# Mixture-of-experts routing: another order of the routing steps, the scatters and the shared expert

**Trace summary.** One profiled execution on the slowest core, in us unless ns is written; L12 is line 12 of the kernel. 1 busy time (PEld: TensorE's weight loads), 2 busy tenths in 40 slices (PEclk: granted clock), 3 DMA queues, 4 the chain that ended last, 5 costly groups with the idle time before them and its releaser, 6 DMA issues. The chain is left out here.

```text
span 760.5 us, 11248 instructions
## 1 busy us (share of the span) xinstructions
PE 501.5 (66%) x3597; PEld 350.7 (46%) x3597; DVE 473.2 (62%) x1134; ACT 287.9 (38%) x572; POOL 265.3 (35%) x319
## 2 busy tenths in 40 slices
PE   2299687788287797896994575347868788590006
PEld 2165576664154466896994234112433333240006
DVE  1283799884377636342443878477768772576984
ACT  1124200001584441453553101114657477167544
POOL 1510244453166417475453213632223201007700
PEclk9555999899597999898997767556999899695558
DMA  6590000000343301314113400222222200000001
GB/s 159 126 138 1 1 0 0 0 0 2 102 142 92 111 11 52 114 54 119 34 33 117 74 0 0 81 67 77 66 80 67 74 3 4 0 1 0 0 0 55
DMA packets 47119, 39.14 MB, mean 51 GB/s; under 512 B 5894, under 2 KB 41930, under 8 KB 47066
## 3 DMA queue, kind: packets, MB, share of 16 engines
q1 hardware_dynamic: 44058, 33.14, 16.2%
q0 software_dynamic: 3008, 5.34, 2.2%
HBM read 24.68 MB, written 12.53 MB: 49 GB/s over the span
## 5 line engine op out<-in xcount | busy, mean ns | idle before, releaser
L1932 DVE TENSOR_REDUCE neg_max<-PS 128x4 f32<-128x1024 f32 x64 | 76.5, 1222 | 27.1 <-PE PS L1600 26.3
L1789 ACT ACTIVATE pt<-PS 128x1024 f32<-128x1024 f32 x64 | 65.5, 1024 | 47.8 <-PE PS L1625 47.6
L1026 ACT ACTIVATE hid<-PS,b1T 128x128 f32<-128x128 f32 x184 | 52.4, 368 | 67.2 <-PE PS L869 66.3
L488 POOL TENSOR_TENSOR qs<-state,qT 128x1024 f32<-128x1024 f32 x16 | 38.0, 2388 | 89.0 <-DVE state L1108 72.3
L595 POOL DMA_INDIRECT y_dram<-hid,xs x46 | 44.1, 958 | 44.0 <-DVE hid L1311 39.5
L1108 DVE TENSOR_TENSOR_SCAN state<-rhoT,upd 128x256 f32<-128x256 f32 x64 | 54.8, 916 | 1.2
L869 PE MATMUL PS<-hid 128*128 128x128 f32 x368 | 52.4, 288 | 0.3
L674 PE MATMUL PS<-wo_rep,qs 128*128 128x128 f32 x256 | 38.0, 319 | 19.2 <-POOL qs L488 19.2
L877 PE MATMUL PS<-w2a,hid 128*128 x368 | 49.9, 280 | 0.6 <-ACT hid L1026 0.6
L869 PEld LDWEIGHTS PS<-hid 128*128 128x128 f32 x368 | 47.7, 203 | 0.8 <-DVE hid L1302 0.7
L674 PEld LDWEIGHTS PS<-wo_rep,qs 128*128 128x128 f32 x256 | 36.6, 232 | 22.3 <-issue 22.3
(11 more groups left out here) (341 smaller groups left out, 1186.6 us busy)
## 6 DMA issues: line engine op xcount, KB each, us to landing
max_bc<-max_dram SPq DMA_DIRECT2D x8, 512.0 KB, 4.0
xs_dram<-pad_rows SPq DMA_DIRECT2D x4, 774.0 KB, 13.4
parts_dram<-qk_parts SPq DMA_DIRECT2D x8, 384.0 KB, 3.2
w2a<-in_L_ffn_We SPq DMA_DIRECT2D x8, 256.0 KB, 5.5
w1a<-in_L_ffn_We SPq DMA_DIRECT2D x1, 2048.0 KB, 9.1
y_tok<-y_dram SPq DMA_DIRECT2D x4, 512.0 KB, 5.5
xs<-xs_dram SPq DMA_DIRECT2D x2, 774.0 KB, 7.3
q_st<-parts_dram SPq DMA_DIRECT2D x16, 96.0 KB
```

Of the source, the lines that this page charges most:

```text
L488: pool.tensor_tensor(qs[g][:], state[g][:], qT[:, ds(b * T, T)].unsqueeze(1).broadcast_to([P, HALF, T]), ALU.mult).then_inc(s1[f"qs{g}"], 1)
L1026: act.activation(hid2[i % 2][:, k, :], PS[:, i % 2, ts(k, P)], ACT.Silu, bias=b1T[:, ds(now + k, 1)]).then_inc(s3["t_hid"], 1)
L1789: act.activation(pt[n % NPB][:], PS[:, 4:6, :].rearrange("p h (n t) -> p h n t", t=T), ACT.Exp).then_inc(s5["exp_ready"], 1)
L1932: dve.tensor_reduce(neg_max[:, :, :, g].rearrange("p n h -> p h n"), PS[:, ts(f % 2, HG), :].rearrange("p h (n t) -> p h n t", t=T), axis= ...
```

**Old kernel.**

- time, median of 3 runs: 761.66 us (758.89 to 763.28)
- the profiled execution's own time: 762.29 us
- its span: 760.5 us
- mean granted TensorE clock: 0.803
- TensorE matmul busy: 501.5 us (66%)
- VectorE busy: 473.2 us (62%)
- ScalarE busy: 287.9 us (38%)
- GpSimd busy: 265.3 us (35%)
- scatters (L568) on GpSimd, 32: 31.5 us busy
- tile outputs (L595) on GpSimd, 46: 44.1 us busy

**Task.**

```python
def _L0_ffn_ref(x, Wr1, br1, Wr2, br2, Ws1, bs1, Ws2, bs2, We1, be1, We2, be2):
    E = 8
    K = 2
    ...
    xf = x.reshape(-1, Cc)
    logits = jax.nn.relu(xf @ Wr1 + br1) @ Wr2 + br2
    gates = jax.nn.softmax(logits, axis=-1)
    tg, ti = jax.lax.top_k(gates, K)
    tg = jax.nn.softmax(tg / K, axis=-1)
    out = jax.nn.silu(xf @ Ws1 + bs1) @ Ws2 + bs2
    for e in range(E):
        h = jax.nn.silu(xf @ We1[e] + be1[e]) @ We2[e] + be2[e]
        w = jnp.sum(tg * (ti == e), axis=-1)
        out = out + w[:, None] * h
    return out.reshape(Bb, Tt, Cc)
...
x = x + _L0_attn_ref(_layernorm(x, axis=-1), ...)
x = x + _L0_xattn_ref(_layernorm(x, axis=-1), ctx_1024, ctx_1024, ...)
x = x + _L0_ffn_ref(_layernorm(x, axis=-1), ...)
x = x + _L1_attn_ref(_layernorm(x, axis=-1), ...)
x = x + _L1_xattn_ref(_layernorm(x, axis=-1), ctx_1024, ctx_1024, ...)
x = x + _L1_ffn_ref(_layernorm(x, axis=-1), ...)
```

**Patch.** The order of the work is changed in four places, and nothing that is computed. On VectorE `logits_top(0)` moves ahead of the last `scale_add`, `choose(0)` ahead of the normalised rows of the last chunk, `positions(0)` ahead of the addition of the shared expert's first chunk, and the additions of chunks 1 to 3 behind `positions(1)`. On TensorE `ranks(0)` moves from behind `down(0)` to a place behind `route_in(2)`, `route_out(3)` ahead of `up(1)`, and `ranks(1)` ahead of `up(3)`; the counts are written to other columns of banks 6 and 5 in place of bank 7, and `ranks` and `down(1)` wait for other steps of the router. On ScalarE `silu(0)` moves ahead of `turned_x(2)` and `gate_exp(1)` ahead of `silu(2)`. On GpSimd the small constants `prio` are set earlier, ten scatters of the second group are issued ahead of the first tile's output, and the other six behind the outputs of tiles 1, 3, 5, 7, 9 and 11.

```diff
--- before.py
+++ after.py
@@ -85,7 +85,7 @@
         max_dram = nc.dram_tensor("max_dram", [R, T], F32).ap()
         NEG = -1e30
         TOK, NUM = (0, 1), (6, 5)
-        LOGIT, DOWN = (6, 5), (4, 6)
+        LOGIT, RANK, DOWN = (6, 5), (6, 5), (4, 6)
         V_STEP = 13
         SBANK = (2, 3, 4, 7)
 
@@ -546,15 +546,15 @@
                     pool.memset(r1T[i][NR:, :], 1.0).then_inc(s3["ones_ready"], 1)
                 pool.wait_ge(s3["ones_ready"], 2)
                 root(4)
+                for e in range(E):
+                    pool.memset(prio[:, e:e + 1], float(E - e)).then_inc(s3["prio_set"], 1)
+                pool.wait_ge(s3["prio_set"], E)
                 ln_pool(pool, s3, 1)
                 root(5)
                 root(6)
                 root(7)
                 ln_pool(pool, s3, 2)
                 ln_pool(pool, s3, 3)
-                for e in range(E):
-                    pool.memset(prio[:, e:e + 1], float(E - e)).then_inc(s3["prio_set"], 1)
-                pool.wait_ge(s3["prio_set"], E)
                 xr_bits = xr.bitcast(I32)
                 ids = [0]
 
@@ -583,7 +583,7 @@
                 pool.wait_ge(s3["xs_stored"], 16 * TPC)
                 for m in range(2 * NN):
                     scatter(0, m)
-                for m in range(4):
+                for m in range(10):
                     scatter(1, m)
                 for i in range(NTI):
                     pool.wait_ge(s3["y_ready"], i + 1)
@@ -593,8 +593,8 @@
                         pool.sem_inc(reused, 1)
                     rows = xs[:].bitcast(U32)[:, i, D:D + 1]
                     pool.indirect_dma_start(y_dram[:, :], bass.IndirectOffsetOnAxis(rows, 0), y_buf[i % NY][:], None).then_inc(s3[f"y_out{i % NY}"], 16)
-                    if i % 3 and i < 18:
-                        scatter(1, 4 + 2 * (i // 3) + i % 3 - 1)
+                    if i % 2 and i < 12:
+                        scatter(1, 10 + i // 2)
             @block.tensor
             def _(pe):
 
@@ -792,7 +792,7 @@
                     else:
                         pe.wait_ge(s3["r1_ready"], NCH)
                         if c:
-                            pe.wait_ge(s3["route"], 2)
+                            pe.wait_ge(s3["route"], POS_STEP[0] - 3)
                     pe.wait_ge(s3["hid_ready"], IC * c + IC)
                     for j in range(TPC):
                         for k in range(IC):
@@ -802,15 +802,12 @@
 
 
                 def ranks(g):
-                    if g:
-                        pe.wait_ge(s3["route"], TILE_STEP * (g - 1) + 27)
-                    else:
+                    if g == 0:
                         pe.wait_ge(s3["consts"], 3)
-                        pe.wait_ge(s3["xnT_ready"], NCH)
                     pe.wait_ge(s3["route"], TILE_STEP * g + HOT_STEP)
                     flat = hot[:].rearrange("p n e -> p (n e)")
-                    pe.matmul(PS[:, 7, 0:NN * E], tri[:], flat, start=True, stop=True)
-                    pe.matmul(PS[:, 7, NN * E:2 * NN * E], ones_sq[:], flat, start=True, stop=True).then_inc(s3["rank_ps"], 1)
+                    pe.matmul(PS[:, RANK[g], 2 * P:2 * P + NN * E], tri[:], flat, start=True, stop=True)
+                    pe.matmul(PS[:, RANK[g], 3 * P:3 * P + NN * E], ones_sq[:], flat, start=True, stop=True).then_inc(s3["rank_ps"], 1)
 
                 turn_num(B - 2)
                 turn_x(0)
@@ -826,17 +823,17 @@
                 up(0)
                 turn_x(2)
                 route_in(2)
+                ranks(0)
                 turn_x(3)
                 route_out(2)
                 route_in(3)
+                route_out(3)
                 up(1)
-                route_out(3)
                 down(0)
-                ranks(0)
                 up(2)
                 down(1)
+                ranks(1)
                 up(3)
-                ranks(1)
                 down(2)
                 down(3)
                 for c in range(NCH):
@@ -1006,14 +1003,14 @@
                 squares(B - 1)
                 routed(1)
                 gate_exp(0)
+                silu(0)
                 turned_x(2)
                 routed(2)
                 turned_x(3)
-                silu(0)
                 routed(3)
                 silu(1)
+                gate_exp(1)
                 silu(2)
-                gate_exp(1)
                 silu(3)
                 act.wait_ge(s3["route"], TILE_STEP * NR_G)
                 bias_at = lambda i: act.value_load(tile_b[:, i:i + 1], min_val=0, max_val=(E - 1) * IC)
@@ -1236,11 +1233,11 @@
 
                     dve.wait_ge(s3["consts"], 4)
                     dve.wait_ge(s3["rank_ps"], g + 1)
-                    got = PS[:, 7, 0:NN * E].rearrange("p (n e) -> p n e", e=E)
+                    got = PS[:, RANK[g], 2 * P:2 * P + NN * E].rearrange("p (n e) -> p n e", e=E)
                     row = lambda t: t[:].rearrange("p e n -> p (e n)")
                     wide = lambda t: t[:].unsqueeze(2).broadcast_to([P, E, NN])
                     tiles = ts(g, GTI)
-                    step(dve.tensor_copy(tot[:], PS[:, 7, NN * E:2 * NN * E].rearrange("p (n e) -> p e n", e=E)))
+                    step(dve.tensor_copy(tot[:], PS[:, RANK[g], 3 * P:3 * P + NN * E].rearrange("p (n e) -> p e n", e=E)))
                     step(dve.tensor_tensor_scan(row(inc), row(keep), row(tot), 0.0, ALU.mult, ALU.add))
                     step(dve.tensor_scalar(pad_t[:], inc[:, :, NN - 1], 1.0 / P, (P / 2 - 0.5) / P, ALU.mult, ALU.add))
                     step(dve.tensor_scalar(pad_t[:], pad_t[:], ROUND, ROUND, ALU.add, ALU.subtract))
@@ -1267,20 +1264,19 @@
                 square_sum(B - 1)
                 scale_add(B - 2)
                 stats3(2)
+                logits_top(0)
                 scale_add(B - 1)
-                logits_top(0)
                 stats3(3)
                 ln_rows(dve, s3, 2, xr)
+                choose(0)
                 ln_rows(dve, s3, 3, xr)
-                choose(0)
-                add_shared(0)
                 positions(0)
                 logits_top(1)
-                add_shared(1)
                 choose(1)
+                add_shared(0)
                 positions(1)
-                add_shared(2)
-                add_shared(3)
+                for c in range(1, NCH):
+                    add_shared(c)
                 for c in range(NCH):
                     dve.wait_ge(s2["v_ps"], c + 1)
                     bias = xv_bias[:].unsqueeze(1).broadcast_to([P, TPC, D]).rearrange("p n (h d) -> p n h d", d=DK)
```

**Effect.** Run time went down by 2.5%.

The changed kernel took 741.16 us (median of 4 runs, 739.78 to 741.75) against 760.27 us before (757.09 to 763.28): ratio 0.9746, 95% interval 0.9701 to 0.9792, so 19.1 us faster where 16.4 was forecast, and inside the range of 740 to 752 us. A second set of runs of the same kernel gave 744.21 us against 760.13, ratio 0.976 (0.9703 to 0.9817). Its profiled execution took 740.85 us, with a span of 739.1 us.

The account below looks back on a forecast made before the run. TensorE's program order and two waits for scattered rows were taken to set the time where the change acts. Removing 5.75 + 2 + 7.13 + 1.5 = 16.4 us gave a forecast of 745.3 us, range 740 to 752.

Parts of the forecast that it names:

- The first scatter 14 us sooner: On GpSimd, with positions(0) ahead of the shared expert: first scatter near 266 us instead of 280.55, 14 us sooner.
- The wait for the first tile goes, 5.75 us: TensorE, after its other work ends at 300.1 us: the 5.75 us wait for the first sorted tile disappears.
- The wait at the change of groups goes, 7.13 us and 1.5 of slow matmuls behind it: TensorE before tile 23: last scatter falls near tile 11, removing the 7.13 us wait and about 1.5 us of slow matmuls.
- The part of GpSimd, that 18 issues keep up with twelve tiles: GpSimd in the first twelve tiles: 18 issues take 22.7 us against about 24 us of tiles, so it keeps up.
- TensorE's holes between routing and shared expert, 2 us: TensorE, router interleaved with shared expert: some 2 us of holes close, since the shared expert waits less for ScalarE.
- Nothing later gives it back: Stages behind the last output: no saving is lost, as the next stage starts from the last output at 409.2 us.
- The way to slower, ten scatters that hold up the first output, to 767 us: Second group's positions no sooner: first output delayed 7.6 us less 6.3 slack, GpSimd's queue full, about 767 us; slower chance 0.02.
- The sum: Whole change: 5.75 + 2 + 7.13 + 1.5 = 16.4 us saved.

**Why the prediction was right, and which step was mis-sized.**

**The cause.** The change removes two waits of TensorE for scattered token rows, and each goes by its own part. The new order of the routing lets the first group's scatters start ahead of the shared expert's results: the wait ahead of the first sorted tile, 5.75 us, fell to nothing, and the stretch from the end of the value matmuls, TensorE's last work ahead of those tiles, to the first tile's output went from 12.6 to 6.3 us. The new placement of the second group's scatters removes the wait at the change of groups, 7.13 us: the last of them is issued 14.6 us ahead of the tile that needs it instead of 7.2. With the new order alone the kernel took 746.9 and 749.2 us and kept a wait of 7.3 and 7.6 us there; with the new placement alone it took 750.7 us and kept 5.4 us at the first tile; with both it took 741.2 and 744.2 us. The kernel before, measured beside them, took 760.1 to 760.9 us. The two savings in ratio, 1.5 to 1.8% and 1.3%, sum to somewhat more than the 2.4 to 2.5% of both together, by less than the intervals of 0.6% on each leave open; a part of the surplus is clock, as with the new order alone TensorE ran the second `up` in 3.70 us both times and with both parts in 6.34 and 6.35. Of the new order, ScalarE's part alone was put back (below); what VectorE's order, TensorE's order, the counts' other columns and the earlier constants are each worth was not measured.

**The first scatter 14 us sooner: right.** Counted from the shared expert's first matmul, which removes the chance of the stages ahead, it came 27.1 us behind it in the kernel before (280.55 - 253.43) and 13.6 us in the changed one (262.62 - 249.01): 13.5 us sooner, where 14 were forecast.

**The wait for the first tile goes, 5.75 us: right.** Between the end of the value matmuls and the first output 6.3 us were saved, the wait and a few tenths of slow matmuls behind it.

**The wait at the change of groups goes, 7.13 us and 1.5 of slow matmuls behind it: right.** The tiles' outputs spread over 96.5 and 96.7 us before and over 87.9 and 87.6 after, 8.9 us less against 8.6 forecast. In the kernel before the first tile behind the wait took 3.7 us (357.71 to 361.40 us) where the others took 1.9, which is the slow part. TensorE's granted clock in that stretch rose from 0.96 and 0.95 to 1.00; with the new order alone, which keeps the standstill, it was 0.95 and 0.96, with the new placement alone 1.00. The part of GpSimd, that 18 issues keep up with twelve tiles, was right too: they went out nearly back to back, no engine waited for an output, and from the sixteenth output on GpSimd waited for VectorE again.

**TensorE's holes between routing and shared expert, 2 us: the step that was mis-sized.** The prediction expected some 2 us from idle time of TensorE that closes there, because the shared expert waits less for ScalarE. The idle time (the holes) from the shared expert's first `up` to the end of the value matmuls closed by more: it was 4.55 us in both profiles of the kernel before and 1.58 and 1.59 us in those of the changed one. Of the 4.55 us, 2.20 us ahead of the second `up` were a wait for ScalarE, and 1.49 us ahead of the second ranks were a wait for VectorE; both are gone, and the prediction named only ScalarE. The length of the stage does not show this by itself: it went only from 46.7 and 49.1 us to 46.3 us, 0.4 us by one pair of profiles and 2.8 by the other. What moves it is the clock during the first two `up`. These are their lines in the kernel before, first profile:

```profile
253.43 5.23 PE L787 MATMUL PS<-xnT,ws 128*128 128x512 f32 x8 [1.21 <-DVE hh L1163]
265.82 5.40 PE L787 MATMUL PS<-xnT,ws 128*128 128x512 f32 x8 [2.20 <-ACT hid L994]
```

and in its second:

```profile
248.66 6.56 PE L787 MATMUL PS<-xnT,ws 128*128 128x512 f32 x8 [1.20 <-DVE hh L1163]
262.37 6.54 PE L787 MATMUL PS<-xnT,ws 128*128 128x512 f32 x8 [2.20 <-ACT hid L994]
```

The two together took 10.6 us in the one and 13.1 in the other, which is the difference between 46.7 and 49.1; in the changed kernel they took 13.1 us both times. The rest of the stage took 36.0 us in both profiles before and 33.2 in both after, so closing the holes was worth 2.8 us, against the 2 forecast. These are windows of the changed kernel over the first, the second and the third `up`:

```profile
249.00:256.00 7.00, 6.99 (x12) 3.00 (x12) 6.35 (x30) 3.29 (x5) 2.24 (x4) 0.56 0.65 219
263.40:269.60 6.20, 6.20 (x9) 2.64 (x10) 0.57 (x3) 1.99 (x3) 4.68 (x6) 0.56 0.15 49
273.20:276.60 3.40, 3.40 (x10) 1.53 (x9) 2.99 (x13) 3.13 (x4) 2.79 (x3) 1.00 0.18 58
```

The first number behind GpSimd's is the granted clock. At a mean of 0.56, mostly the lower level of 1.2 GHz, the eight matmuls of an `up` took 6.72 and 6.34 us; at 1.00, which is 2.4 GHz, they took 3.60. The engine had been busy all through the first `up`, and stood 0.77 us shortly ahead of the second. The Trainium skill, "TensorE: Matmul & The Clock Gate", "Part 1: The HAM clock gate", names two states of the clock gate, 1.2 and 2.4 GHz; the trace agrees, with durations of an `up` near 3.6 and near 6.7 us and mixtures between them. With the new order and the old placement of the scatters the stage took 41.9 and 42.9 us at 0.96 and 0.93 granted, with holes just as short (1.75 and 1.59 us) and the same 0.77 us ahead of the second `up`. No instruction of any engine differs between that kernel and the changed one up to the second `up`, so the work that the placement moves cannot be what slowed it. What lowered the clock in both profiles of the changed kernel is open.

**ScalarE's share of that step.** The prediction named ScalarE as what the shared expert waits for. With ScalarE's order of before put back into the changed kernel it took 750.4 us against 744.2, with TensorE's holes at 6.98 us in place of 1.59. So moving the first silu ahead of the turned chunk and the second group's exponentials ahead of the third silu is worth more by itself in the new order (4.3 us from the first `up` to the last output, 6.2 in the medians) than the 2 us that stood for all holes: without it the new order makes holes of its own, 2.99 us ahead of the router's last logits and 2.88 us ahead of the second ranks.

**Nothing later gives it back: right.** The stages behind the last output took 351.3 and 351.1 us before and 349.6 and 349.5 us after. These 1.6 us were in no term of the sum, and no run showed their cause. Two profiles of one kernel, the new order alone, had 348.5 and 350.3 us, so they may be chance.

**The way to slower, ten scatters that hold up the first output, to 767 us: did not come.** It rested on positions of the second group that come no sooner than before. In the changed kernel the last cast of those positions ended 35.7 us behind the start of the first `up`, in the kernel before 39.9 (35.8 and 42.4 in the second profiles). The ten scatters began at 284.80 us, and GpSimd then stood idle ahead of the first output:

```profile
284.80 0.95 POOL L568 DMA_INDIRECT xs_dram<-wq_pair,pos_u  x1 [1.62 <-DVE pos_u L1252]
...
301.63 0.96 POOL L595 DMA_INDIRECT y_dram<-hid,xs  x1 [4.34 <-DVE hid L1307]
```

Its price was wrong too. With the routing as late as before and the ten scatters ahead of the first output the kernel took 750.7 us. The first output was issued 1.7 us late, near the 1.3 us that the prediction has (7.6 less 6.3), and nothing further came of it: four output buffers stand between VectorE and GpSimd, no engine waited for an output, and from the sixteenth output on GpSimd waited for VectorE again. The 767 us gave no credit for the wait at the change of groups, which the same placement removes.

**The sum.** The stretch that the change acts on took 155.8 and 158.4 us before and 140.5 and 140.2 after, 16.8 us less by the means, against the 16.4 forecast; with the 1.6 us behind it 18.4. Without the first two `up`, whose clock differed, it took 145.1 and 145.3 us before and 127.5 and 127.1 after, 18.0 us less: 6.3 ahead of the first output, 2.8 for the holes and 8.9 in the tiles, each somewhat more than forecast. The measured differences of the medians are 19.1 and 15.9 us. In the eight profiles that stretch starts anywhere from 248.7 to 254.7 us, so single executions differ by several microseconds ahead of the change.

**What to carry to other kernels.**

A stage that hands rows over by scatters cannot start before the last of them has landed, so the issues belong ahead of whatever their engine does next with slack; a first output that was 1.7 us late cost nothing here. Look for a free engine standing in front of another stage's result with the start of the critical chain behind it in its program, and for the interval between the last issue and the first use of the data: here about 7.2 us of chain (350.48 to 357.71 us), covered or not covered, was the gain. Where an interleaving closes holes on TensorE, compare the stage apart from the matmuls that ran at another clock: here its bare length gave 0.4 or 2.8 us for the same change, by the pair of profiles.

**What the runs showed of the hardware that was not expected.**

An indirect DMA occupies GpSimd for 0.95 us with 0.30 us to the next, 1.26 us in all back to back, for scatters and outputs alike, and an output lands 2.2 us after its issue at the median (46 outputs, 2.2 to 6.3 us in the changed kernel, 2.2 to 3.3 before), a scatter after 2.5 and 2.4 us. The Trainium skill, "DMA: Bandwidth & Descriptors", section "Anatomy of one DMA — SWDGE (gpsimd) path", gives a fixed cost of about 2.0 us for a DMA issued from GpSimd, with the movement of the bytes on top; the trace agrees at 2.2.

The same work ahead of the change took from 248.7 to 254.7 us in eight profiles, and TensorE's granted clock over it from 0.80 to 0.85. Two profiles of the changed kernel alone have 249.0 and 253.8 us. Cut at the same events, the stages compare to a few tenths of a microsecond where the clock was the same.
